# Merging the additive attention's tiles inside the tile loop, and a sooner turn of the scores

### Which function is being tuned?

```python
# layer 2, "additive": HEADS = 4, OUT_CH = 32
projected = (x @ W).reshape(N, HEADS, OUT_CH)
src = projected[row]; dst = projected[col]
scores = jnp.einsum('ehc,hc->eh', jnp.tanh(src + dst), att)
scores = jnp.exp(scores - jnp.max(scores, axis=0, keepdims=True))   # best over all edges, per head
out = segment_sum(src * scores[:, :, None], col, N)
normalizer = segment_sum(scores, col, N)
out = out / jnp.maximum(normalizer, 1e-12)[:, :, None]
# layer 3, "GAT": 2 heads of 128, softmax over the edges of each destination node
e = leaky_relu(xl[src] + xr[dst], 0.2); alpha = segment_softmax(einsum('ehd,hd->eh', e, att), dst)
out = segment_sum(xl[src] * alpha[..., None], dst).mean(heads) + h @ res_W + bias
```

### What does the change do?

1. `merge_additive` is gone. A new class, `RunningMerge`, works inside the additive loop. The 202 tiles are cut into parts of 12 (`2 * DEEP`), the last of 10. While a part's successor runs through the loop, the part's best is found and joined to the running best, the old sums in `acc` are rescaled by the change (ScalarE, in four pieces), and the part's `partial` rows are scaled; during the following part's first four tiles, VectorE adds them into `acc`, three windows a tile. All adds are VectorE's, GpSimd has none.
2. What the loop doesn't cover is done behind it (`tail_turns`, `tail_reads`, `tail_raise`): the adds of the last two parts, 22 windows, and the last rescaling, on VectorE.
3. The additive loop turns the scores 4 tiles behind (it was 5) and sums 5 behind (7); the GAT loop turns 4 behind (5), sums 5 (6), turns the sums 6 (7). The additive loop's head is unrolled three rounds instead of one.
4. `fa` and `fb` are no longer cleared in the projection nor joined in `divide_additive`; the zeros of `partial` are written by VectorE at the start of `attend`.
5. `divide_gat`: the second head's product goes to ScalarE and its addition to GpSimd; VectorE did both heads.

```diff
+    def scale_piece(self, dve, part, i, bank):
+        lo, hi = part.piece(i)
+        tiles = bass.ds(part.first + lo, hi - lo)
+        p = self.planes[:, 0, tiles, :].rearrange("p t n -> p (t n)")
+        dve.tensor_tensor(p, p, bank[:, 320:320 + (hi - lo) * WIN], ALU.mult)
+        dve.tensor_copy(self.planes[0:self.heads, 1, tiles, :].rearrange("p t n -> p (t n)"),
+                        bank[0:self.heads, 400:400 + (hi - lo) * WIN]).then_inc(self.scaled, 1)
+
+    def add_tiles(self, dve, part, lo, hi):
+        k = self.k
+        for i, at in zip(range(lo, hi), window_bases(k, dve, part.first + lo, hi - lo)):
+            wait_count(dve, self.added, part.first + i)
+            w = k.acc[:, :, bass.ds(at, WIN)]
+            dve.tensor_tensor(w, w, self.planes[:, :, bass.ds(part.first + i, 1), :].rearrange("p z t n -> p z (t n)"),
+                              ALU.add).then_inc(self.added, 1)
...
+    def rescale(self, act, part, i):
+        k, half = self.k, self.k.n_nodes // 2
+        act.wait_ge(self.raised, part.g + 1)
+        wait_count(act, self.added, part.first)
+        lo = i % 2 * half
+        lanes, factor = (slice(0, P), k.small[:, 1:2]) if i < 2 else (slice(0, self.heads), k.small[0:self.heads, 2:3])
+        sums = k.acc[lanes, i // 2, lo:lo + half]
+        act.mul(sums, sums, factor).then_inc(self.rescaled, 1)
...
+    def behind_turn(self, dve, t):
+        part, past = self.of(t, 1), self.of(t, 2)
+        if past is not None and t.slot < 4:
+            if t.slot == 0:
+                dve.wait_ge(self.scaled, 3 * past.g + 3)
+                dve.wait_ge(self.rescaled, 4 * past.g + 4)
+            self.add_tiles(dve, past, t.slot * ADDS, t.slot * ADDS + ADDS)
+        if part is None:
+            return
+        if t.slot == 0:
+            self.find_least(dve, part)
+        elif t.slot == 2:
+            self.find_change(dve, part)
+        elif t.slot == 4:
+            self.sum_best(dve, part)
+        elif t.slot == 7:
+            self.spread_columns(dve, part)
...
+    def tail_reads(self, dve):
+        k = self.k
+        past, last = self.tail()
+        banks = [k.bank[4][:, :], k.bank[5][:, :]]
+        self.find_least(dve, last)
+        for i in (1, 2):
+            dve.wait_ge(self.tail_ready, i)
+            self.scale_piece(dve, past, i, banks[i - 1])
+        dve.wait_ge(self.tail_ready, 3)
+        self.take_least(dve, banks[0])
+        self.find_change(dve, last)
+        dve.wait_ge(self.scaled, 3 * past.g + 3)
+        dve.wait_ge(self.rescaled, 4 * past.g + 4)
+        self.add_tiles(dve, past, 0, DEEP)
+        dve.wait_ge(self.tail_ready, 4)
+        self.take_best(dve, banks[1])
+        self.sum_best(dve, last)
+        self.add_tiles(dve, past, DEEP, past.size)
+        self.spread_columns(dve, last)
+        dve.wait_ge(self.added, last.first)
+        sums = k.acc[0:self.heads, 1, :]
+        dve.tensor_scalar(k.acc[:, 0, :], k.acc[:, 0, :], k.small[:, 1:2], None, ALU.mult).then_inc(self.rescaled, 1)
+        dve.tensor_scalar(sums, sums, k.small[0:self.heads, 2:3], None, ALU.mult).then_inc(self.rescaled, 1)
+        for i in range(3):
+            dve.wait_ge(self.tail_ready, 5 + i)
+            self.scale_piece(dve, last, i, banks[i % 2])
+        dve.wait_ge(self.scaled, 3 * last.g + 3)
+        dve.wait_ge(self.rescaled, 4 * last.g + 2)
+        self.add_tiles(dve, last, 0, last.size)
+        dve.wait_ge(self.added, k.tiles)
...
                 if gat:
-                    over_tiles(pe, k.tiles, [(3, scores), (1, features), (7, turn_sums), (4, turn_top), (5, turn),
-                                             (6, sums)], ring=ring)
+                    over_tiles(pe, k.tiles, [(3, scores), (1, features), (6, turn_sums), (4, turn_top), (4, turn),
+                                             (5, sums)], ring=ring)
                 else:
-                    over_tiles(pe, k.tiles, [(3, scores), (1, features), (5, turn), (7, sums)], ring=ring)
+                    over_tiles(pe, k.tiles, [(3, scores), (1, features), (4, turn), (5, sums)], head=3, ring=ring)
+                    merge.tail_turns(pe, weight_ready)
...
+                if merge:
+                    dve.wait_ge(lo.turned, len(local_blocks(k)))
+                    dve.memset(k.partial[:, k.tiles * WIN:2 * k.tiles * WIN], 0.0)
...
                 def edge_weights(t):
                     dve.wait_ge(turned, t.t + 1)
+                    if merge:
+                        if t.slot == 9 and (not isinstance(t.rounds, int) or t.rounds > 0):
+                            dve.wait_ge(kept, t.rounds * ring)
+                        merge.read_turn(dve, t, merge_bank(t))
                     wait_count(dve, sums_ready, t.t - 1)
                     dve.tensor_copy(k.edge_rows[t.two][:, 0:SUB * cells], weight_bank(t)).then_inc(weight_ready, 1)
+                    if merge:
+                        merge.behind_turn(dve, t)
...
             clears=[(k.acc[:, :, :], 0.0), (k.running[:, :], NEAR)], fetch=[(k.sources[:, :], k.ins["src_edges"])])
...
         attend(k, "add", k.soft1, k.table1, k.parts1)
-        merge_additive(k)
```

More of the change, by code:

```diff
@@ L55 @@
 MERGED = 8
+ADDS = 3
 LN_EPS = 1e-5
@@ L278, in load_everything @@
     k.attr = [rows[:, 0:2 * P] for rows in k.edge_rows]
-    k.factor = k.edge_rows[0][0:k.soft1.cells, 0:T]
+    k.factor = k.wide[0:k.soft1.cells, 0, 1024:1024 + T]
+    k.factor_cells = k.wide[0:k.soft1.cells, 0, 1280:1280 + 2 * DEEP * WIN]
+    k.sum_cells = k.wide[0:k.soft1.cells, 0, 1536:1536 + 2 * DEEP * WIN]
     k.table1 = nc.dram_tensor("table1", [N, F], F32).ap()
@@ L1660, in scatter_filtered, with __init__, piece, columns @@
     repeated(k, one_pass, rows=True)
+class Part:
+    def __init__(self, k, g):
+        self.g, self.first = g, g * 2 * DEEP
+        self.size = min(2 * DEEP, k.tiles - self.first) if isinstance(g, int) else 2 * DEEP
+    def piece(self, i):
+        lo = i * BATCH
+        return lo, min(lo + BATCH, self.size)
+    def columns(self, table):
+        return table[:, bass.ds(self.first, self.size)]
+class RunningMerge:
+    STEPS = 9
+    def __init__(self, k, st):
+        self.k, self.a, self.heads, self.cells = k, k.soft1, HEADS1, k.soft1.cells
+        self.planes = k.partial[:, :].rearrange("p (z t n) -> p z t n", z=2, n=WIN)
+        self.new, self.change = k.best[0:1, 0:HEADS1], k.best[0:1, HEADS1:2 * HEADS1]
+        self.step, self.raised, self.scaled = st.sem("m_step"), st.sem("m_raised"), st.sem("m_scaled")
+        self.rescaled, self.added = st.sem("m_rescaled"), st.sem("m_added")
+        self.tail_ready = st.sem("m_tail_ready")
+    def parts(self):
+        return ceil_div(self.k.tiles, 2 * DEEP)
+    def of(self, t, behind):
+        g = t.rounds - behind
+        return None if isinstance(g, int) and g < 0 else Part(self.k, g)
+    def at(self, part, step):
+        return part.g * self.STEPS + step
+    def turn_least(self, pe, part, bank):
+        pe.wait_ge(self.step, self.at(part, 1))
+        return pe.transpose(bank[0:1, 320:320 + self.cells], self.k.small[0:self.cells, 3:4],
+                            self.k.ident[0:self.cells, 0:self.cells])
+    def spread_best(self, pe, part, bank):
+        pe.wait_ge(self.step, self.at(part, 4))
+        return pe.matmul(bank[:, 320:320 + 2 * self.heads], self.k.ones[0:1, :], self.k.best[0:1, :], start=True,
+                         stop=True)
+    def spread_piece(self, pe, part, i, bank):
+        pe.wait_ge(self.step, self.at(part, 9))
+        lo, hi = part.piece(i)
+        pe.matmul(bank[:, 320:320 + (hi - lo) * WIN], self.a.own[:, :], self.k.factor_cells[:, lo * WIN:hi * WIN],
+                  start=True, stop=True)
+        return pe.matmul(bank[0:self.heads, 400:400 + (hi - lo) * WIN],
+                         self.a.own[:, :].rearrange("p (h c) -> p h c", h=self.heads)[:, :, 0],
+                         self.k.sum_cells[:, lo * WIN:hi * WIN], start=True, stop=True)
+    def find_least(self, dve, part):
+        dve.tensor_reduce(self.k.small[0:self.cells, 3:4], part.columns(self.k.neg_top[0:self.cells, :]), AX.X,
+                          ALU.min).then_inc(self.step, 1)
+    def take_least(self, dve, bank):
+        dve.tensor_reduce(self.new, bank[0:1, 320:320 + self.cells].rearrange("p (h n) -> p h n", h=self.heads), AX.X,
+                          ALU.min).then_inc(self.step, 1)
+    def find_change(self, dve, part):
+        k = self.k
+        dve.wait_ge(self.step, self.at(part, 2))
+        dve.tensor_tensor(self.new, self.new, k.running[:, :], ALU.min).then_inc(self.step, 1)
+        dve.wait_ge(self.step, self.at(part, 3))
+        dve.tensor_tensor(self.change, self.new, k.running[:, :], ALU.subtract).then_inc(self.step, 1)
+        dve.wait_ge(self.step, self.at(part, 4))
+        dve.tensor_copy(k.running[:, :], self.new).then_inc(self.step, 1)
+    def take_best(self, dve, bank):
+        k, cells, heads = self.k, self.cells, self.heads
```

(205 more changed lines are left out.)

17 lines of the change are left out of this document (5 added, 12 removed).

### What does the profiler show before the change?

The page is one execution under the profiler, slowest core; times in us unless marked ns, Lnnn a source line. Parts: engine busy times, 40 slices in busy tenths (PEclk is TensorE's granted clock), DMA queues, the critical chain, the costliest instruction groups (busy, mean ns, idle before and its releaser), DMA issues. The chain is left out here.

```text
span 4485.7 us, 88756 instructions
## 1 busy us (share of the span) xinstructions
PE 3814.7 (85%) x22200; PEld 2115.2 (47%) x22200; DVE 2830.3 (63%) x8075; ACT 1596.8 (36%) x4348; POOL 2867.4 (64%) x3179
## 2 busy tenths in 40 slices
PE   2998766898889896489999999943999999999977
PEld 1334343555555452345555555512556656655652
DVE  7997032333333335667777777756788888888859
ACT  3775023333333332333333333302222222222217
POOL 1122227777777773577777777742688888888862
PEclk8999886888887875699999999956999999999989
DMA  2222523222222220244444444400566666666650
GB/s 87 83 84 67 166 70 97 69 70 68 68 69 69 70 68 11 77 131 124 124 123 124 125 124 124 118 1 23 98 104 103 105 105 103 105 105 103 105 101 15
DMA packets 377386, 402.31 MB, mean 90 GB/s; under 512 B 86425, under 2 KB 322470, under 8 KB 376998
## 3 DMA queue, kind: packets, MB, share of 16 engines
q0 software_dynamic: 151904, 198.72, 22.5%
q1 hardware_dynamic: 225350, 202.21, 15.4%
HBM read 312.91 MB, written 87.78 MB: 89 GB/s over the span
## 5 line engine op out<-in xcount | busy, mean ns | idle before, releaser
L1651 POOL DMA_INDIRECT sums<-gathered,idx x606 | 988.5, 1631 | 215.8 <-issue 172.4
L877 POOL DMA_INDIRECT gathered<-table,sources x952 | 901.7, 947 | 306.5 <-issue 285.8
L1513 PE MATMUL bank<-wide 128*128 128x512 bf16 x3636 | 851.3, 379 | 0.0
L1859 ACT ACTIVATE msg<-bank,neg_top 80x512 f32<-80x512 f32 (+1 forms) x404 | 275.7, 682 | 1242.7 <-PE bank L1803 1056.7
L877 POOL DMA_INDIRECT wide<-table,sources x464 | 438.5, 945 | 141.4 <-issue 135.6
L1513 PEld LDWEIGHTS bank<-wide 128*128 128x128 bf16 x3636 | 347.2, 98 | 364.3 <-issue 1.4
L1915 DVE COPY edge_rows<-bank 128x320 f32<-128x320 f32 (+1 forms) x404 | 185.0, 458 | 471.5 <-PE bank L1826 460.2
L1901 DVE TENSOR_REDUCE neg_raw<-bank 80x1 f32<-80x512 f32 (+1 forms) x404 | 276.7, 685 | 195.3 <-PE bank L1795 189.4
L1894 DVE TENSOR_TENSOR zact<-zact,bank 128x512 f32<-128x512 f32 x404 | 259.6, 684 | 198.6 <-ACT zact L1851 198.6
L1200 POOL TENSOR_TENSOR acc<-acc,msg 128x20 f32 x404 | 108.2, 268 | 425.0 <-issue 245.9
L1774 PE MATMUL bank<-ident,gathered 128*128 128x128 f32 x1360 | 277.2, 315 | 117.0 <-DMA gathered<-table,sources 97.7
(11 more groups left out here) (391 smaller groups left out, 7213.4 us busy)
## 6 DMA issues: line engine op xcount, KB each, us to landing
zact<-in_src_flat SPq DMA_DIRECT2D x202, 192.0 KB, 3.2
edge_rows<-in_attr_rows SPq DMA_DIRECT2D x202, 128.0 KB
dst_pair<-local_rows SPq DMA_DIRECT2D x177, 128.0 KB, 3.1
gathered<-table,sources POOLq DMA_INDIRECT x952, 2.5
dst_pair<-local_rows SPq DMA_DIRECT2D x202, 64.0 KB
counts<-wide SPq DMA_DIRECT2D x4, 3000.0 KB
counts<-fm_ab SPq DMA_DIRECT2D x4, 3000.0 KB
wide<-counts SPq DMA_DIRECT2D x4, 3000.0 KB, 11.1
```

Source lines behind the costliest of these rows:

```text
L877: pool.indirect_dma_start(out=g[:, j, :], out_offset=None, in_=table, in_offset=bass.IndirectOffsetOnAxis(ap=mine, axis=0)).then_inc(rows_ ...
L1513: pe.matmul(k.bank[b][:, :], k.split[t.two][:, c, :], k.source_hot[t.two][:, b * CHUNK:(b + 1) * CHUNK], start=first, stop=c == PARTS - 1, ...
L1651: pool.indirect_dma_start(out=k.sums[j], out_offset=bass.IndirectOffsetOnAxis(ap=k.idx[t.slot][:, j:j + 1], axis=0), in_=out_rows(t)[:, j, ...
L1859: act.activation(raised(t), score_bank(t), ACT.Exp, bias=k.neg_top[lanes(t), bass.ds(t.t, 1)], accum_out=k.weight_sum[lanes(t), bass.ds(t. ...
```

### How fast was the old version?

| | us |
|---|---|
| median of 3 runs | 4486.12 |
| the profiled execution's own time | 4487.44 |
| its span in the profile | 4485.7 |
| PE busy | 3814.7 (85%) |
| PE weight load busy | 2115.2 (47%) |
| DVE (VectorE) busy | 2830.3 (63%) |
| ACT (ScalarE) busy | 1596.8 (36%) |
| POOL (GpSimd) busy | 2867.4 (64%) |

### What was expected?

GpSimd's gather issue was taken to bound both attention loops; 54 us from the serial merge plus smaller terms of 4, 2.7, 5 and 2 us made 68 us, 4486 - 68 = 4418 us, range 4398 to 4444 us.

### What happened to the run time?

Change in run time: -1.6%.

| | before | after |
|---|---|---|
| median, us (8 runs each) | 4486.4 | 4414.17 |
| lowest to highest, us | 4481.95 to 4491.05 | 4411.71 to 4419.27 |
| the profiled execution's own time, us | 4487.44 | 4409.64 |
| its span, us | 4485.7 | 4407.9 |

The ratio of after to before is 0.9839, with a 95% interval of 0.9828 to 0.9849: the change makes the kernel 72 us faster. The two spans differ by 77.8 us, more than the medians, since the profiled execution of the changed kernel was faster than all eight of its timed runs.

The account below looks back on a forecast made before the run.

Parts of the forecast that it names:

- The largest term: Behind the additive loop: 84.1 us of serial stretch goes, 27 us of tail and 3.3 us change of stage return; 54 us saved.
- one stretch that was put at no change: The additive loop's gathers: expected to keep their pace, 5.0 us a tile, 1005 us for 202 tiles, with the merge inside.
- The loop is bound by the gathers, so work put into it is free.: Both attention loops: GpSimd issuing gathers sets the pace, 5.0 us a tile, so the merge put into one should be free.
- The serial stretch of 84.1 us goes, a tail of 27 us and a change of stage of 3.3 us come back.: From the additive loop's last kept sum to the first turn of `divide_additive`: 54 us saved.
- The small steps and scaled pieces: In the tail behind the additive loop: small steps with TensorE and ScalarE, and five scaled pieces, estimated at 11 us.
- The additive loop drains two tiles sooner, 4 us.: End of the additive loop: two tiles fewer to drain, about 2 us of TensorE each, 4 us saved.
- The clear ahead of the projection, 2.7 us.: Ahead of the projection's copies: the clear of 2.73 us goes, 2.7 us saved.
- `divide_gat`, 5 us.: Division behind the GAT layer: half of its products, about 0.28 us each, are given up, some 5 us net saved.
- The GAT loop drains one tile sooner, 2 us.: End of the GAT loop: one tile fewer to drain, 2 us saved.
- The other side: a merge step that waits holds the loop up, 81 us.: Additive loop: waiting merge steps stretch tiles to 5.4 us, 81 us lost, about 4499 us; unlikely (slower by over 0.2%: 0.04).

### Why was the prediction right?

Forecast were 4418 us, 68 us less than before; measured were 4414.17 us, 72.2 us less. The main cause is the one forecast: the merge no longer stands behind the additive loop but runs under it, while GpSimd's gathers set the loop's pace, and the merge moved alone gave 61.9 us. That the total came so near is in part luck. The largest term was 10 us too low, the others were off by 0.5 to 2.6 us, one stretch that was put at no change lost 2.3 us, and by the two profiled executions the gain is 77.8 us, 10 us over the forecast.

1. **The loop is bound by the gathers, so work put into it is free.** Right, and the main cause of the gain. With the merge moved into the loop, the clear of the second sums gone with it, and the lags and `divide_gat` as they were, the kernel took 4425.2 us against 4487.1 us, 61.9 us less. GpSimd issues a gather every 1.25 us, four a tile. The 808 gathers spanned 1008.8 us with the merge outside and 1011.0 us with it inside. Three times the adds inside the loop left them at 1011.0 us. With a fourth of the additive gathers left out the kernel before took 260 us less, 251.0 of them between the first and the last gather, so it was they and not TensorE, busy 90% of the loop, that set the pace. The forecast said the same of the GAT loop; its 808 gathers go at the same pace (1010.8 us before, 1011.2 us after), but no run tried it.

2. **The serial stretch of 84.1 us goes, a tail of 27 us and a change of stage of 3.3 us come back.** The mechanism is right, the size of the tail was not: from the last kept sum to the division it is 20.3 us in all, so 63.8 us are gained there and not 54. Of it the 22 adds take 6.9 us, 0.31 each. Forecast were 9, from the 4.95 us that 12 adds took in the first group of the old merge, 0.41 each. Two groups later the same trace had them at 0.32:

```profile
1756.34 3.88 DVE L1979 TENSOR_TENSOR acc<-acc,partial 128x40 f32 x12 [1.16 <-issue]
```

   In the four groups of its loop they stood about 0.47 us apart; why they differ no run shows. The loads of window bases take 3.4 us (3.5 were forecast), the two rescalings 3.7 us (3.6), and the change of stage, from the last add's end at 1739.2 us to the turn at 1741.25 us, 2.1 us (3.3). The small steps and scaled pieces, estimated at 11 us, are left with 20.3 - 16.1 = 4.2 us. That is the term that was mis-sized: they are some 0.15 to 0.35 us each, and the round trips through TensorE and ScalarE (0.2 to 2.1 us of work) run under the adds, base loads and rescalings that stand between their ends; the longest wait of VectorE for TensorE that is left is 0.68 us.

3. **The additive loop drains two tiles sooner, 4 us.** Not shown as put, and the number came near by luck. The drain, from the last gather's start to the last kept sum, went from 25.4 to 20.1 us, but at least three things act on it. The first is TensorE's clock. In the kernel before, the granted clock fell to 0.50, the lower of its two levels, in the drain, and stayed there; these are busy time (count), clock, DMA share and GB/s of TensorE in it:

```profile
1705.00:1710.00 5.00, 4.40 (x16) 0.50 0.02 3
1710.00:1715.00 5.00, 5.00 (x16) 0.50 0.00 0
```

   With one additive gather in four left out and all else as in the kernel before, it was at 1.00:

```profile
1455.00:1460.00 5.00, 5.00 (x32) 1.00 0.00 0
```

   and the drain took 15.8 us in place of 25.4, though what is done behind the last gather is the same. So the clock can be worth up to 9.6 us there. The forecast's 2 us a tile is itself a price at 0.50: eight matmuls of a tile's sums take 1.91 us at that level and 1.06 us at 1.00. In the changed kernel the clock fell too, but was back at 1.00 before the end,

```profile
1710.00:1715.00 5.00, 4.94 (x28) 0.78 0.00 0
1715.00:1720.00 5.00, 4.14 (x32) 1.00 0.02 5
```

   and with the merge moved and the old lags kept it was at 1.00 through most of the drain, which took 21.5 us:

```profile
1705.00:1710.00 5.00, 5.00 (x32) 1.00 0.01 3
1710.00:1715.00 5.00, 4.31 (x37) 1.00 0.00 0
```

   The second is the merge, which makes the drain longer: in the changed kernel TensorE had ended the last sums at 1718.82 us, but ScalarE copied them only at 1720.25 us, behind a rescaling of 1.63 us. With the new lags and no merge in the loop the drain took 16.2 us, with the clock at 0.69 to 0.89 in its stretches of 5 us:

```profile
1710.00:1715.00 5.00, 4.92 (x28) 0.79 0.00 2
```

   The third are the lags, and what they are worth stays open: no two kernels that differ in this loop's lags alone had the same clock in the drain, and each drain is that of one profiled execution. The Trainium skill (TensorE: Matmul & The Clock Gate, What's actually happening) gives the same two levels and says that the engine's recent work sets them. The levels agree with these traces; but in the kernel before the clock stayed at 0.50 from 1710 to 1725 us, where TensorE was busy all the time, and why one drain regained the clock and another didn't, no run here shows.

4. **The clear ahead of the projection, 2.7 us.** Right: the first copy of the projection came 3.3 us sooner (672.00 to 668.66 us). The zeroing of `partial` that came in its place takes 3.42 us on VectorE, beside the first gathers, which kept their pace.

5. **`divide_gat`, 5 us.** Right in kind, low in size: 26.2 to 18.6 us, 7.6 us. A chunk of 512 took VectorE 3.15 us (0.69 for the sum and 2.29 for 8 products, with the gap to the next), and now takes 1.76 us, ScalarE and GpSimd working beside it; TensorE's turns wait for half as many of VectorE's products. With only the lags and this division changed the kernel took 4475.4 us against 4487.1, 11.7 us less; in its trace this division gave 6.9 us (26.2 to 19.3), and the additive loop's drain 9.2 us.

6. **The GAT loop drains one tile sooner, 2 us.** The traces show 1.2 us from its first gather to its last kept sum, and its drain alone was 20.8 to 22.3 us in three kernels with the old lags and 17.6 to 22.2 us in four with the new; it isn't separated from the clock.

7. **The other side: a merge step that waits holds the loop up, 81 us.** It didn't come. The strongest sign against it was in the page of before: VectorE busy a third of the loop. It had more room than that tells: 296 us of 600 changed nothing. What the gathers lost in the changed kernel is 2.3 us of 1008.8; with the merge and the old lags they spanned 1009.4 us, with the new lags and no merge 1009.2, and no run says what the rest went to.

The merge moved alone and the rest alone give 61.9 and 11.7 us, 73.6 us together against 72.2 us for the whole. The intervals of the two (53 to 73 us and 7 to 19 us) leave room for some us that hang on both; beyond that, no part of the gain needs the two together.

### What carries over to other kernels?

When a loop is paced by one queue that nothing else can speed up (here GpSimd's gathers, one every 1.25 us without a wait), a serial stage behind it can be cut into parts and put under it on the engines with room, even with its chain of small dependent steps: give each step a tile of its own, as here, so that it waits for something that ended a tile ago (no run tried it packed closer). What stays behind the loop is the last two parts; price it by more than one group of rows, start to start, and count a round trip through another engine only where nothing stands between its ends.

A busy share of TensorE is no bound until it is read beside the granted clock: 90% at 0.82 gave way to 94% at 0.99 and a tile a quarter shorter. And a stretch of some 20 us that holds TensorE's work is not priced from one profile: the same steps took 25.4 us at the lower level and 15.8 us at the higher.

### What did the hardware show that was not expected?

- TensorE had more room than its busy share told, and its granted clock was higher in the run with less time for a tile. In the additive loop it was busy 539.6 of 600 us at a mean granted clock of 0.82, for 4.5 us a tile. With a tile every 3.75 us it was busy 377.5 of 400 us at 0.99, for 3.5 us a tile, and the gathers kept following one another at 1.25 us.
- VectorE's 128x40 additions, 120 in 600 us or three times as many, beside GpSimd's gathers cost these nothing that can be told apart: 1011.0 us for 808 gathers in both.
- In a drain the clock can stay at its lower level though TensorE is busy all the time: 0.50 from 1710 to 1725 us in the kernel before, 1.00 throughout in the same steps when one gather in four was left out.
- A VectorE memset of 128x4040 (3.42 us) beside the first gathers left them at 0.94 to 0.95 us each.
